# Token shift by transfers within SBUF for six MLP parts, a last sequence that ends in single blocks, and a new order of steps

## The chip, the cores and the metric

The kernel runs on the 8 cores of one Trainium2 chip. Each core computes two of the 16 sequences by itself, with all the weights; no core waits for another. The metric is the device time of the slowest core in microseconds (us). The engines of a core are named as in the profile: PE (TensorE, with PEld for its weight loads), DVE (VectorE), ACT (ScalarE), POOL (GpSimd) and SP (SyncE, which issues DMAs here). Each works through its own queue in order, and semaphores tie the queues together.

## The reference

Input: 16 sequences of 512 tokens with 128 features, float32.

```
x = x + LN(SSD(LN(x)))                    # SSD: a state-space block of one head
y = LN(x)
for layer in 0, 1:
    h = shift(y)                          # features 64..127 come from the token before
    q, k, v = h @ wqkv                    # 8 heads of 64
    q, k = rotary(l2norm(q) * qs), rotary(l2norm(k) * ks)
    y = y + local_attention(q, k, v) @ wo # windows of 64 tokens, each with the one before
    h = LN(shift(y)) * g + b
    a, g = h @ w1 + b1                    # 2 x 341 columns
    y = y + (a * gelu(g)) @ w2 + b2
out = x + LN(y)
```

What matters here is the second `shift`. Token t of the MLP's input has features 0 to 63 of token t and features 64 to 127 of token t - 1, and the layer norm goes over this mixed row.

## The kernel before

Tokens lie on the 128 partitions, so that a sequence is four blocks of 128 tokens (`BLK`), and an MLP part is half a sequence, two blocks (`HB` = 2, `HT` = 256). All the work is cut into some 970 named steps, `(name, sequence z, layer, which block or half)`. `ORDER` is one list of all of them, written out by hand; every engine goes through it and executes the steps that are its own, so that it sets each engine's queue. `BANKS` gives each product its bank of PSUM. `WARM_UPS` says ahead of which PE step how many products of zeros are executed (L617, 128x128 by 128x512 in bf16), which fill time in which PE would stand idle; there are 64. They are executed once the step's bank is free, ahead of its other waits.

Up to some 60 us in, the kernel works on the SSD block and the first projections. From then on the steps of the two sequences and of attention, projections and MLP are mixed, and the PE queue goes from one to the other. The last steps belong to sequence 1, layer 1, whose second MLP part nothing is left to run beside.

An MLP part `(z, layer, h)` has these steps:

- `x_turn` (PE, L702): the part's two blocks of `xres` (tokens after attention) are transposed into PSUM, features on partitions. It waits for `wo_add` of the second block, which adds the attention's output (DVE, L1374).
- `x_lo` (ACT, L913) copies features 0 to 63 into `hM`, `x_hi` (DVE, L1184) copies features 64 to 127 one column to the right. This is the shift: a token is a column here. The last column of a half goes to the next half.
- `turn_h` (PE, L712) transposes `hM` back into PSUM, tokens on partitions.
- `ln_stats` (DVE, L1197 to L1202), `ln_rstd` (POOL, L1411) and `ln_apply` (DVE, L1215) normalize it into `hn`. `resid_bias` (POOL, L1438) adds b2 to the tokens beside them.
- `turn_hn` (PE, L718), `ln_affine` (ACT, L985, two writes) and `hn_rest` (DVE, L1178) make the two float32r parts of the transposed rows.
- `up` (PE, L730 to L732, 6 products), `gelu` (ACT, L996) and `gate` (DVE, L1265), three times, once for each chunk of the 341 columns; `down` (PE, L741) and `resid` (DVE, L1273).
- In layer 1 there follow `ln_stats`, `ln_rstd`, `ln_apply` of the kind "out" and `store`, the transfer of the result.

The counts that the waits ask for follow the list `STEPS`, in which a part's steps stand before the next part's. Steps of one name are therefore executed in that list's order: `ln_stats` of a part always comes after the output's `ln_stats` of the part before it.

SP's queue holds the transfers: the loads, then `v_shift` and `v_next`, which copy 64 partitions of V to other partitions of SBUF for the windows (L582, L589), and the stores (L594).

## Time and profile before

| what | value |
|---|---|
| time, median of 3 runs (lowest to highest) | 229.19 us (228.97 to 229.21) |
| time of the profiled execution | 229.04 us |
| its span (first to last instruction, slowest core) | 227.0 us |
| spans of the eight cores | 225.2 to 227.0 us |
| PE busy | 210.9 us (93%), 2109 products |
| ACT, DVE, POOL busy | 175.7 (77%), 172.3 (76%), 145.7 us (64%) |
| chain that ended last | PE 51%, DVE 22%, issue 11%, ACT 10%, POOL 4% |

The profiled execution took 2.0 us more than its span; this lies around the program. "Busy" PE counts a product from its start to its modelled end, and products overlap, so that a busy PE is not one at its peak. The views that cut the span in windows give each engine's busy time and instructions in it, the TensorE clock that was granted as a share of full speed, the mean busy share of the 16 DMA engines and what they moved.

### The profile page before, as it was taken

How to read it: one execution, taken by the hardware profiler on the slowest of the kernel's cores; microseconds unless marked ns; L12 is line 12 of the kernel's file. 1: busy time of each engine (PE TensorE's matmuls, PEld its weight loads, DVE VectorE, ACT ScalarE, POOL GpSimd, SP SyncE). 2: the span in 40 equal slices, each digit the busy share in tenths (PEclk: the TensorE clock that was granted, in tenths of full speed). 3: DMA queues.
4: the chain of work that ended last, by engine and by line, in shares of the span. 5: the costliest groups of instructions: out<-in, count | busy, mean ns of one | idle time of the engine just before them, and what ended most of it. 6: DMA issues, size and time to landing. Idle time of an engine off the chain costs nothing.

```text
span 227.0 us, 6278 instructions; the slowest of 8 cores (225.2 to 227.0 us)
## 1 busy us (share of the span) xinstructions
PE 210.9 (93%) x2109; PEld 170.5 (75%) x2109; DVE 172.3 (76%) x481; ACT 175.7 (77%) x546; POOL 145.7 (64%) x156
## 2 busy tenths in 40 slices
PE   8999999999999999999989989999989999998780
PEld 2686656677788898879879878998878988778360
DVE  6868999999989887696588699458796664824534
ACT  2457345798899999969999799899999979793220
POOL 0415357979899999986838559967599465530501
PEclk9969999999999999999999999999999999999998
DMA  5890022310021002110011022021110000100000
GB/s 154 257 246 26 3 75 95 84 29 3 1 66 30 3 0 51 26 25 0 3 26 23 3 49 69 3 49 23 39 36 3 3 3 4 46 23 3 23 0 23
DMA packets 7649, 9.25 MB, mean 41 GB/s; under 512 B 776, under 2 KB 5442, under 8 KB 7618
## 3 DMA queue, kind: packets, MB, share of 16 engines
q1 hardware_dynamic: 7460, 8.79, 14.7%
q8 instruction: 17, 0.28, 0.5%
q14 instruction: 14, 0.11, 0.2%
q10 hardware_dynamic: 158, 0.07, 0.1%
HBM read 4.66 MB, written 0.52 MB: 23 GB/s over the span
## 4 chain that ended last, share of the span: by engine, by line
PE 51%; DVE 22%; issue 11%; ACT 10%; POOL 4%; POOLq 0%; DVEq 0%; ACTq 0%
PE shared L902 5%; PE shared L893 5%; PE shared L879 4%; ACT probs L1088 4%; PE shared L763 4%; PE shared L872 4%; PE shared L617 3%; PE shared L741 3%; PE shared L610 3%; PE shared L611 3%; PE shared L612 3%; PE shared L730 2%; DVE ss L1301 2%; DVE rs L1293 2%; POOL probs L1452 2%
## 5 line engine op out<-in xcount | busy, mean ns | idle before, releaser
L1088 ACT ACTIVATE probs<-shared,nmx 128x128 f32<-128x128 f32 x128 | 45.5, 378 | 5.5 <-DVE nmx L1358 5.2
L1452 POOL TENSOR_TENSOR probs<-probs,rl 128x512 f32<-128x512 f32 x32 | 33.9, 1062 | 22.0 <-DVE rl L1365 19.5
L1446 POOL TENSOR_TENSOR rot<-rot,rs 128x512 f32<-128x512 f32 x32 | 41.3, 1295 | 1.5 <-DVE rs L1293 1.5
L1470 POOL TENSOR_TENSOR rot<-rot,rnorm 128x512 f32<-128x512 f32 x32 | 33.6, 1053 | 5.4 <-ACT rnorm L1012 4.7
L872 PE MATMUL shared<-kT,qT 64*64 64x128 f32 x512 | 30.7, 269 | 0.0
L872 PEld LDWEIGHTS shared<-kT,qT 64*64 64x64 f32 x512 | 28.0, 133 | 1.9
L1088 ACT ACTIVATION_READ_ACCUMULATOR probs<-shared,nmx 128x1 f32 x128 | 27.7, 216 | 0.0
L1292 DVE TENSOR_TENSOR rot<-shared,tab_c 128x512 f32<-128x512 f32 x32 | 21.8, 681 | 4.6 <-PE shared L763 2.4
L1411 POOL TENSOR_TENSOR rstd<-veps,minus_half 128x2 f32<-128x2 f32 x12 | 8.4, 702 | 26.2 <-DVE veps L1202 26.0
L610 PE MATMUL shared<-wqkv_hi,hT_hi 128*128 128x512 f32 x48 | 22.6, 471 | 0.4 <-issue 0.3
L617 PE MATMUL shared<-zeros_h 128*128 128x512 bf16 x64 | 20.9, 432 | 1.5 <-DVE zeros_h L1375 1.0
L1004 ACT ACTIVATE sq<-shared 128x512 f32<-128x512 f32 x32 | 19.0, 600 | 3.9 <-PE shared L612 2.9
L1358 DVE TENSOR_REDUCE nmx<-shared 128x4 f32<-128x512 f32 x32 | 21.8, 680 | 0.1
L1293 DVE TENSOR_TENSOR rs<-shared,tab_s 128x512 f32<-128x512 f32 x32 | 21.7, 680 | 0.0
L1265 DVE SCALAR_TENSOR_TENSOR uT<-shared,pars,gates 128x256 f32<-128x256 f32 (+1 forms) x24 | 11.1, 479 | 12.1 <-ACT gates L996 11.8
L879 PE MATMUL shared<-cst,probs 128*128 128x128 f32 x128 | 19.5, 276 | 0.7 <-POOL probs L1452 0.7
L1301 DVE TENSOR_REDUCE ss<-sq 128x16 f32<-128x1024 f32 x16 | 19.3, 1207 | 0.0
L763 PE MATMUL shared<-cst,rot 128*128 128x128 f32 x128 | 18.9, 276 | 0.4 <-POOL rot L1470 0.2
L913 ACT ACTIVATE probsT<-shared 128x512 f32<-128x512 f32 x32 | 18.9, 606 | 0.3 <-PE shared L879 0.3
L612 PE MATMUL shared<-wqkv_hi,hT_lo 128*128 128x512 f32 x48 | 18.9, 395 | 0.0
L611 PE MATMUL shared<-wqkv_lo,hT_hi 128*128 128x512 f32 x48 | 18.9, 394 | 0.0
L893 PE MATMUL shared<-probsT,v_even 128*64 128x64 f32 x256 | 16.6, 228 | 0.6 <-ACT probsT L913 0.4
(160 smaller groups left out, 547.6 us busy)
## 6 DMA issues: line engine op xcount, KB each, us to landing
v_even<-v_odd SPq DMA_DIRECT2D x28, 128.0 KB, 2.3
wqkv_s<-in_L_ffn_wqkv_dram SPq DMA_DIRECT2D x2, 768.0 KB, 5.6
w_s<-in_L_ffn_w_dram SPq DMA_DIRECT2D x2, 341.0 KB
xin<-in_L_attn_x_dram SPq DMA_DIRECT2D x2, 256.0 KB, 4.5
ropes<-const_dram SPq DMA_DIRECT2D x1, 512.0 KB, 4.1
wo_s<-in_L_ffn_wo_dram SPq DMA_DIRECT2D x2, 256.0 KB, 5.7
out_dram<-xnew SPq DMA_DIRECT2D x4, 128.0 KB, 1.9
cst<-const_dram SPq DMA_DIRECT2D x2, 192.0 KB, 3.9
```

Of the source, the lines that this page charges most:

```text
L610: mm(to, hT_hi[z][:, of], w_hi, start=True, stop=False)
L611: mm(to, hT_hi[z][:, of], w_lo, start=False, stop=False)
L617: mm(to, zeros_h[:, 0, :], zeros_h[:, :, :].to_broadcast([P, 4, P]), start=True, stop=True)
L763: last = turn(to[:, c * P:(c + 1) * P], rot[:, n % 2, a, c * P:(c + 1) * P], ident)
L872: last = mm(to[WIN * b:WIN * (b + 1), h * P:(h + 1) * P], qT[z][r:r + DH, h, lo:lo + WIN], keys, start=False, stop=h == 3, skip_group_chec ...
L879: last = turn(to[:, h * P:(h + 1) * P], probs[:, (n - 1) % 2, h, :], ident)
L893: last = mm(to[g * DH:(g + 1) * DH, c * P + row:c * P + row + WIN], values[:, m, 2 * c + g, :], probsT[:, g, c, row:row + WIN], start=True ...
L1088: last = activation(probs[:, (n - 1) % 2, h, :], bank("scores", z, layer, arg)[:, h * P:(h + 1) * P], ACT.Exp, bias=nmx[:, (n - 1) % 2, h: ...
L1293: v.tensor_tensor(o, swapped[:, :, ::-1, :], signed.unsqueeze(1).to_broadcast([P, HEADS, 2, hf]), ALU.mult).then_inc(s_rope, 1)
L1446: g.tensor_tensor(rot[:, slot, a, :], rot[:, slot, a, :], rs[:, slot, a, :], ALU.add).then_inc(s_rope_add, 1)
L1452: g.tensor_tensor(pair, pair, rl[:, (n - 1) % 2, :].unsqueeze(2).to_broadcast([P, 4, P]), ALU.mult).then_inc(s_p_norm, 1)
L1470: g.tensor_tensor(x, x, scale, ALU.mult).then_inc(s_qk_scale, 1)
```

## The change

`LAST` is sequence 1 of layer 1. `pieces` gives each MLP part its blocks; the last sequence's second half becomes two parts of one block each. In the six other parts (both sequences in layer 0, sequence 0 in layer 1, two halves each) `x_turn`, `x_lo`, `x_hi` and `turn_h` are gone. A step `x_shift` of SP writes the shifted tokens into a new tile `xsh`, by three transfers within SBUF, and `ln_stats` and `ln_apply` read them from there and no longer from PSUM.

```diff
+LAST = (1, 1)
+def pieces(z, layer):
+    return ((0, 1), (2,), (3,)) if (z, layer) in (LAST, (LAST[0], "out")) else ((0, 1), (2, 3))
 def mlp_steps(z, layer, h):
-    s = [(n, z, layer, h) for n in ("x_turn", "x_lo", "x_hi", "resid_bias", "turn_h", "ln_stats", "ln_rstd", "ln_apply",
-                                    "turn_hn", "ln_affine", "hn_rest")]
+    s = [(n, z, layer, h) for n in
+         (("x_turn", "x_lo", "x_hi", "resid_bias", "turn_h") if (z, layer) == LAST else ("x_shift", "resid_bias"))
+         + ("ln_stats", "ln_rstd", "ln_apply", "turn_hn", "ln_affine", "hn_rest")]
...
-        hM = [sb(f"hM{z}", [P, T]) for z in range(2)]
+        hM = sb("hM", [P, T])
+        xsh = sb("xsh", [P, BLK, D])
...
+                    elif name == "x_shift":
+                        blocks = span(z, layer, arg)
+                        on = slice(blocks.start + 1, min(BLK, blocks.stop + 1))
+                        sp.wait_ge(s_wo_add, count.after("wo_add", z, layer, blocks.stop - 1))
+                        sp.wait_ge(s_ln_apply, count.nth("ln_apply", count.after("ln_apply", z, layer, arg) - 2))
+                        if arg == 0:
+                            sp.wait_ge(s_ln_apply, count.nth("ln_apply", count.after("ln_apply", z, layer, 0) - 1))
+                        sp.dma_start(xsh[1:P, blocks, D // 2:D], xres[z][0:P - 1, blocks, D // 2:D]).then_inc(s_x_shift, 16)
+                        sp.dma_start(xsh[0:1, on, D // 2:D],
+                                     xres[z][P - 1:P, on.start - 1:on.stop - 1, D // 2:D]).then_inc(s_x_shift, 16)
+                        sp.dma_start(xsh[:, blocks, 0:D // 2], xres[z][:, blocks, 0:D // 2]).then_inc(s_x_shift, 16)
...
                         else:
-                            dve.wait_ge(s_turn_h, count.after("turn_h", z, layer, h))
-                            src = bank("turn_h", z, layer, h)[:, 0:HT].rearrange("p (m d) -> p m d", m=HB)
-                        for k in range(HB):
+                            dve.wait_ge(s_x_shift, N_SHIFT * count.after("x_shift", z, layer, arg))
+                            src = xsh[:, blocks, :]
+                        for k in range(wide):
                             ins = v.bn_stats(stats[:, n % 2, k, :], src[:, k, :])
...
+                        wide = P * len(pieces(z, layer)[h])
                         for n_side, side in enumerate((1, 0)):
-                            part = to[:, n_side * HT:(n_side + 1) * HT]
+                            part = to[:, n_side * HT:n_side * HT + wide]
                             w_hi, w_lo = w1_hi[layer][:, side, of], w1_lo[layer][:, side, of]
-                            mm(part, w_hi, hnT_hi[:, :], start=True, stop=False)
+                            mm(part, w_hi, hnT_hi[:, 0:wide], start=True, stop=False)
...
```

The other steps of an MLP part take `wide` in the same way, the number of blocks of the part (`ln_affine`, `hn_rest`, `gelu`, `gate`, `down`, `resid`, `resid_bias`, the output's steps and `store`, of which there are five now). `ORDER` and `BANKS` are new as a whole, and `WARM_UPS` holds 78 products:

```diff
-    ("wx_turn", 0, 0, 0): 15, ("turn_xn", 0, 0, 0): 1, ("ssd_tok", 0, 0, 0): 1, ("turn_xn", 1, 0, 0): 1,
...
-    ("turn_hn", 1, 1, 1): 13, ("down", 1, 1, 1): 2}
+    ("wx_turn", 0, 0, 0): 18, ("turn_xn", 0, 0, 1): 1, ("ssd_tok", 0, 0, 0): 1, ("ssd_g", 0, 0, 1): 1,
+    ("ssd_tok", 1, 0, 0): 1, ("ssd_off", 0, 0, 0): 1, ("ssd_tok", 1, 0, 1): 2, ("rows", 0, 0, 0): 2,
+    ("ssd_seg", 1, 0, 0): 1, ("ssd_seg", 1, 0, 1): 2, ("ssd_bc", 1, 0, 1): 1, ("ssd_g", 1, 0, 0): 4,
...
+    ("turn_p", 0, 1, (3, 0)): 1, ("wo", 1, 1, 2): 3, ("turn_p", 1, 1, (3, 0)): 1, ("turn_h", 1, 1, 1): 2,
+    ("wo", 1, 1, 3): 2, ("turn_hn", 1, 1, 1): 2, ("turn_h", 1, 1, 2): 3, ("down", 1, 1, 1): 2,
+    ("turn_hn", 1, 1, 2): 12, ("up", 1, 1, (2, 0)): 2, ("down", 1, 1, 2): 1}
```

In the new order the PE queue has these steps between the `wo` that completes a part and the `turn_hn` of that part. Part (0, 1, 1): `turn_k`, `turn_q`, `scores`, `turn_p` twice, `scores`, `pv`, `scores`. Part (1, 0, 1): `turn_p`, `proj_v`, `turn_x`, `scores`, `turn_p`, `turn_q`, `proj`, `turn_k`, `proj`, `pv`, `proj`, `turn_q`. The other four have 12 to 15 such steps there. The end of the queues, from the last block's `pv` on, reads:

```
PE    pv 3, wo 3, turn_hn 1, x_turn 2, turn_h 2, up 1 (three), down 1, turn_hn 2, up 2 (three), down 2
DVE   resid 0, ln_stats out 0, ln_stats 1, ln_apply out 0, ln_apply 1, wo_add 3, x_hi 2, hn_rest 1,
      gate 1 (three), resid 1, ln_stats out 1, ln_stats 2, ln_apply out 1, ln_apply 2, hn_rest 2,
      gate 2 (three), resid 2, ln_stats out 2, ln_apply out 2
ACT   o_evac 3, ln_affine 1, x_lo 2, gelu 1 (three), ln_affine 2, gelu 2 (three)
```

The number is the block for `pv`, `wo`, `wo_add` and the part for the rest: part 1 is block 2 and part 2 is block 3. Before, the PE queue ended in `pv 3`, `down 0`, `wo 3`, `x_turn 1`, `turn_h 1`, `turn_hn 1`, `up 1` (three), `down 1`, with one part of two blocks.

## Rows read from the trace of the kernel before

**Rows 1.** Cores: span and mean granted TensorE clock.

```profile
core 0: 227.0 us, clock 0.988
core 1: 225.7 us, clock 0.995
```

**Rows 2.** Windows: length, busy (instructions) of PE, PEld, DVE, ACT, POOL; clock; DMA share; GB/s.

```profile
20.00:60.00 40.00, 38.29 (x294) 27.16 (x296) 39.04 (x113) 27.30 (x87) 28.66 (x33) 1.00 0.15 41
60.00:209.00 149.00, 144.36 (x1684) 125.41 (x1680) 110.39 (x268) 135.94 (x421) 108.01 (x107) 1.00 0.10 23
```

**Rows 3.** Windows: four microseconds of the SSD block.

```profile
13.00:17.00 4.00, 4.00 (x19) 3.53 (x20) 2.04 (x9) 1.66 (x8) 0.60 (x2) 0.57 0.91 243
```

**Rows 4.** The chain that ended last, in time order: start, us, what.

```profile
0.99 6.10 PE shared L617 x15
94.46 0.44 PE shared L763 x4
...
179.88 0.87 PE shared L872 x16
180.75 1.08 PE shared L893 x32
```

**Rows 5.** Groups by line and form: out<-in, shapes, count | busy, mean ns | idle before.

```profile
L702 PE MATMUL shared<-cst,xres 128*128 128x128 f32 x16 | 3.2, 281 | 0.4 <-issue 0.4
L913 ACT ACTIVATE hM<-shared 64x256 f32<-64x256 f32 x8 | 3.0, 375 | 2.8 <-PE shared L702 2.8
L1184 DVE COPY hM<-shared 64x256 f32<-64x256 f32 x4 | 1.7, 430 | 0.3 <-PE shared L702 0.2
```

**Rows 6.** DMA issues (KB each, us to landing), and the source lines of two issues (duration min/median/max).

```profile
v_even<-v_odd SPq DMA_DIRECT2D x28, 128.0 KB, 2.3
...
L567 SPq DMA_DIRECT2D w_s<-in_L_ffn_w_dram x2: 602/642/682, 10.2 to 12.5; - x2
...
L569 SPq DMA_DIRECT2D w_s<-in_L_ffn_w_dram x2: 872/1000/1127, 10.9 to 13.1; - x2
```

**Rows 7.** Windows: a load in long rows, then two of the V transfers.

```profile
34.00:35.50 1.50, 1.50 (x9) 0.86 (x7) 1.47 (x3) 0.73 (x3) 1.50 (x3) 1.00 0.64 266
39.00:40.00 1.00, 1.00 (x7) 0.53 (x6) 0.97 (x3) 0.71 (x2) 0.92 (x2) 1.00 0.89 205
```

**Rows 8.** Time line of PE around part (0, 1, 1): start, us, line.

```profile
178.49 1.06 PE L902 MATMUL shared<-wo_s,oT 128*128 128x128 f32 x8
...
186.56 0.41 PE L718 MATMUL shared<-cst,hn 128*128 128x128 f32 x2
```

**Rows 9.** Time line of the end of the span.

```profile
206.59 0.60 ACT L913 ACTIVATE oT<-shared 128x512 f32<-128x512 f32 x1 [0.62 <-PE shared L893]
208.08 1.06 PE L902 MATMUL shared<-wo_s,oT 128*128 128x128 f32 x8
211.20 2.97 PE L617 MATMUL shared<-zeros_h 128*128 128x512 bf16 x13
213.33 0.72 DVE L1215 TENSOR_SCALAR hn<-shared,mv,rstd 128x128 f32<-128x128 f32 x2
216.21 0.36 PE L730 MATMUL shared<-hnT_hi,w_hi 128*128 128x256 f32 x1 [1.66 <-DVE hnT_lo L1178]
218.63 0.47 ACT L996 ACTIVATE gates<-shared,pars 85x256 f32<-85x256 f32 x1 [0.23 <-PE shared L732]
219.75 1.57 PE L741 MATMUL shared<-w_s,uT 128*128 128x128 f32 x12 [0.18 <-DVE uT L1265]
221.37 0.42 DVE L1273 TENSOR_TENSOR xres<-shared,xb 128x256 f32<-128x256 f32 x1 [1.76 <-PE shared L741]
224.77 0.37 SPq L594 DMA_DIRECT2D out_dram<-xnew  x1
```

**Rows 10.** Groups by line and form with one block as operand.

```profile
L1088 ACT ACTIVATE probs<-shared,nmx 128x128 f32<-128x128 f32 x128 | 45.5, 378 | 5.5 <-DVE nmx L1358 5.2
L1374 DVE TENSOR_TENSOR xres<-xnew,shared 128x128 f32<-128x128 f32 x8 | 2.2, 281 | 2.2 <-PE shared L902 2.2
```

More of the change, by code:

```diff
@@ L153 @@
          + [s for z, layer in PAIRS for s in attention_steps(z, layer)]
-         + [s for z, layer in PAIRS for h in range(2)
+         + [s for z, layer in PAIRS for h in range(len(pieces(z, layer)))
             for s in mlp_steps(z, layer, h) + (output_steps(z, h) if layer == 1 else [])]
@@ L396, in bank, with span @@
             return shared[:, BANKS[TILES.index((name, z, layer, arg))], :]
+        def span(z, layer, h):
+            of = pieces(z, layer)[h]
+            return slice(of[0], of[-1] + 1)
+        N_STORE = sum(s[0] == "store" for s in STEPS)
         N_SSD = sum(s[0] == "sn_apply" for s in STEPS)
@@ L458, in build @@
         s_store = semaphore("s_store")
+        s_x_shift = semaphore("s_x_shift")
         s_x_turn = semaphore("s_x_turn")
@@ L716, in section @@
                         pe.wait_ge(s_ln_apply, count.after("ln_apply", z, layer, arg))
-                        for k in range(HB):
+                        for k in range(len(pieces(z, layer)[arg])):
                             last = turn(to[:, k * P:(k + 1) * P], hn[:, k, :], ident)
@@ L738, in section @@
                         pe.wait_ge(s_gate, count.after("gate", z, layer, (h, CHUNKS - 1)))
-                        for k in range(HB):
+                        for k in range(len(pieces(z, layer)[h])):
                             for j, size in enumerate(SIZES):
@@ L1189, in section @@
+                        wide = blocks.stop - blocks.start
                         dve.wait_ge(s_ln_apply, count.nth("ln_apply", n - 2))
                         if layer == "out":
-                            dve.wait_ge(s_resid, count.after("resid", z, 1, h))
-                            src = xres[z][:, HB * h:HB * (h + 1), :]
-                        else:
-                            dve.wait_ge(s_turn_h, count.after("turn_h", z, layer, h))
-                            src = bank("turn_h", z, layer, h)[:, 0:HT].rearrange("p (m d) -> p m d", m=HB)
@@ L1196, in section @@
-                        for k in range(HB):
+                            dve.wait_ge(s_resid, count.after("resid", z, 1, arg))
+                            src = xres[z][:, blocks, :]
+                        elif (z, layer) == LAST:
+                            dve.wait_ge(s_turn_h, count.after("turn_h", z, layer, arg))
+                            src = bank("turn_h", z, layer, arg)[:, 0:P * wide].rearrange("p (m d) -> p m d", m=wide)
+                        else:
+                            dve.wait_ge(s_x_shift, N_SHIFT * count.after("x_shift", z, layer, arg))
+                            src = xsh[:, blocks, :]
@@ L1211, in section @@
                         else:
                             dve.wait_ge(s_turn_hn, count.so_far("turn_hn"))
-                            src, dst = bank("turn_h", z, layer, h)[:, 0:HT].rearrange("p (m d) -> p m d", m=HB), hn
-                        for k in range(HB):
+                            dst = hn
+                            if (z, layer) == LAST:
+                                src = bank("turn_h", z, layer, arg)[:, 0:P * wide].rearrange("p (m d) -> p m d", m=wide)
+                            else:
+                                dve.wait_ge(s_sn_apply, N_SSD)
+                                src = xsh[:, blocks, :]
@@ L1215, in section @@
+                        for k in range(wide):
                             last = v.tensor_scalar(dst[:, k, :], src[:, k, :], mv[:, n % 2, k, 0:1],
@@ L1218, in section @@
                             link(last)
-                            dve.wait_ge(s_x1_shift, count.after("x1_shift", z, 0, h))
-                            last = v.tensor_tensor(dst, xin[z][:, half, :], dst, ALU.add)
+                            dve.wait_ge(s_x1_shift, count.after("x1_shift", z, 0, blocks.start // HB))
+                            last = v.tensor_tensor(dst, xin[z][:, blocks, :], dst, ALU.add)
                         last.then_inc(s_ln_apply, 1)
```

98 lines of the change are left out of this document (53 added, 45 removed), and 103 rows, old and new, of tables (BANKS, ORDER).

## The prediction

> **What bounds the kernel now.** I read the cores first. The slowest one spans 227.0 us, and most lie 1.3 to 1.8 us below it; the slow ones had the lower mean clock [rows 1]. The windows show why. In the SSD block, core 0 ran 4 us at a mean granted clock of 0.57, that is mostly at 1.2 of 2.4 GHz, although PE was busy throughout [rows 3]: its products there are small and far apart. Core 1 has no such stretch. It costs the slowest core about 227.0 - 225.6 = 1.4 us.
>
> Then I read which engine is full. From 20 to 60 us it is DVE, 39.04 of 40 us. From 60 to 209 us it is PE, 144.4 of 149 us, with ACT at 91% and DVE at 74% [rows 2]. After 209.14 us, where the last `wo` ends [rows 9], no attention is left, and the time is one chain of latencies through PE, ACT, DVE, POOL and a store, 17.9 us to the end of the span. A removed step counts in the middle if it is PE's, at the end if it lies on the chain.
>
> **The four steps that go, in six parts.** PE loses 2 + 2 transposes in each, 24 in all. Four transposes in a row take 0.44 us, 0.11 each [rows 4] (the 281 ns of one product is its latency, overlapped by the next [rows 5]). 24 x 0.11 = 2.6 us off an engine that is full: **-2.6**. ACT loses 6 x 0.375 = 2.3 us and DVE 6 x 0.43 = 2.6 us [rows 5]; both have free time beside PE, and I count nothing. The ends of the term are -2.6 and 0, the latter if the time saved on PE turns into idle time ahead of another wait.
>
> **The transfers that come.** An `x_shift` moves three pieces. The first takes 127 partitions of two blocks with 64 features, 254 rows of 256 B, 65 KB. No transfer of the trace has 127 partitions. The V transfers, 128 KB over 64 partitions, land 2.3 us after their issue [rows 6]; at 205 GB/s [rows 7] 0.64 us of it is movement, so about 1.65 us is fixed. From below: if 65 KB spread over 16 engines, 1.65 + 0.3, and two more issues of 0.37 us like the store's [rows 9]: 2.7 us. From above: one engine carries all. It moved 205 / (16 x 0.89) = 14.4 GB/s between places of SBUF and 266 / (16 x 0.64) = 26 GB/s in the load with long rows [rows 7], so 4.5 or 2.5 us, and landing after 6.2 or 4.2 us, with the other two pieces behind up to 7.2. The nearest row is L569: 85 partitions and 42 KB took 1.0 us to issue, while L567, 128 partitions and 128 KB, took 0.64 [rows 6]. A number of partitions that 16 doesn't divide is treated unlike, and 127 has no divisor at all. I take **5.2 us**, the middle of the one-engine cases.
>
> The Trainium skill states this as a rule: in "DMA: Bandwidth & Descriptors", section "Why a DMA increments its semaphore by 16 and not by 1", a transfer is split over the largest number up to 16 that divides its slowest dimension, and 127 partitions go to one engine. By that page the first piece is serial and the low end of 2.7 us is out; by the V rows alone it would be possible. The row of L569 leans to the page, and shows no engine.
>
> What waits: `ln_stats` stands in DVE's queue, and behind it `smax`, `rope` and `gate` of the other sequence; on SP the next `v_shift` stands behind the three issues. The chain from the end of `wo` to `turn_hn` is 0.3 (`wo_add`) + 5.2 + 1.0 (stats of two blocks) + 0.75 (power on POOL) + 0.75 (apply [rows 9]) = 8.0 us. What covers it on PE: for part (0, 1, 1) four turns of 0.44, three `scores` of 1.2 (179.55 to 180.75) and a `pv` of 1.08, 6.4 us by [rows 4], stretched as in before, where the same way took 186.56 - 179.55 = 7.0 us [rows 8] for some 6.3 us of steps: 7.0 us. PE stands 1.0 us. For part (1, 0, 1) there are five turns (2.2), four projections of three 512-column products at 0.21 to 0.23 (2.8), `scores`, `pv` and a `turn_x` (2.5) and a product of zeros, 7.7 us, stretched to 8.5: enough. The other four have more. For the DVE queue standing at its head I add 0.4: **+1.4**. Ends: 0 (landing by 4 us) and, at 7.2 us, 3.0 and 1.5 at these two parts and some 0.4 at each other one, +6.
>
> **Three more products ahead of `wx_turn`.** The first 15 took 6.10 us, 0.41 each, at 1.2 GHz [rows 4]; 13 late ones took 2.97 us, 0.23 each [rows 9]. Three more cost 0.7 to 1.2 us if PE gates there, and DVE's full stretch behind them passes it on. I take the low end less what other waits hide: **+0.6**, ends 0 and 1.2.
>
> **The clock in the SSD block.** Up to 17 us the new order holds 22 zero products instead of 18, and the steps lie otherwise. I expect that the stretch at 1.2 GHz goes on every core: **-1.4**; the other end is 0, or a stretch elsewhere.
>
> **The end in single blocks.** Count from the end of `wo` 3. New order: `wo_add`, `x_turn`, `x_lo` behind `ln_affine` 1 in ACT's queue, `turn_h` 2: to 2.1 us (before 2.2). But then `ln_stats` 2 is queued on DVE behind `resid` 1 and `ln_stats` out 1, so the chain goes through part 1: three `up` of 6 products at 0.11 (weights of 128 columns still load, as in a transpose [rows 4], though half the columns stream) 2.1, `gelu` 0.42, `gate` 0.4, `down` 0.95, `resid` 0.3: 6.3 us. Two stats of one block 1.3, the second power 0.8, apply 0.4: 8.8 us, where before `hn` was done at 214.05 - 209.14 = 4.9. From there on one block saves, per step, two blocks against one: `down` 0.78 of 1.57 [rows 9], gates, evacuations and adds 0.1 to 0.15 each (0.47 against 0.378 on ACT, 0.42 against 0.281 on DVE [rows 9, 10]), ten of them 1.25, the output's stats and apply 0.6: 2.6 of 13.0 us, 10.4 left. Sum 19.2 against 17.9, +1.3. Further, `wo` 3 directly follows `pv` 3 and stands for the `o_evac` of 0.60 us [rows 9] that `down` 0 used to cover, +0.7. Against it, the single block's matmuls may stream in half the time (6 `up` x 6 x 0.05 = -1.8). I take **+1.1**, ends -0.7 and +2.0. The 12 zero products ahead of `turn_hn` 2 take 12 x 0.23 = 2.8 us beside 3 us of that wait and gate nothing as long as they run at 2.4 GHz.
>
> **Sum.** -2.6 + 1.4 + 0.6 - 1.4 + 1.1 = -0.9 us on the profiled 229.04, 228.1; the median of the runs lies 0.15 above that execution: **228.2 us**. The rest of the new order I value at 0, ends -1 and +1: 4.6 us of PE idle time from 60 to 209 us [rows 2] is all that it could find.
>
> **Rivals.** *The single engine decides* (slower). The landing is 7.2 us; at `turn_hn` (0, 1, 1) and (1, 0, 1) PE stands 4.5 us, more by DVE's queue, +6 for the +1.4: 232.8 us. For it: 254 short rows one after another, and 7.0 us of cover against 10 us of chain. Against it: four of six parts have room. It turns the sign above a landing of about 6 us. *The clock still falls somewhere* (slower): the whole -1.4 goes, 229.6, and where three products more delay the start and the end is at its dear end, 230.5. *All covered*: landing by 4 us, the end at 0, clock at full speed: -2.6 + 0.6 - 1.4 - 0.5 = -3.9, 225.3; half of that way is 226.5. For it: PE has the fewer steps and ACT and DVE more room. *Nothing arrives*: the 2.6 us become idle time ahead of the exp chain, and the rest cancels, 229.2 us; the change of tile does what it says, but off the path.
>
> **How the numbers follow.** A difference of 0.2% (0.46 us) is about what a measurement of this kernel can tell from none. Chances: the forecast (227.4 to 229.0) 0.38, single engine 0.14, clock 0.19, all covered 0.20, nothing 0.09. Faster: 0.20 and two thirds of the forecast, 0.46; same: a fifth of it, the nothing case and little of the clock case, 0.18; slower 0.36. The likeliest case's own range is 227.4 to 229.0. The range that leaves out a tenth on either side is 225.7 to 231.8.
>
> **What would show it.** Right: 24 transposes fewer from 60 to 209 us and that stretch shorter by 1 to 2 us; DVE's `stats<-xsh` waits for the DMA at two to four parts, longest at (0, 1, 1); landing 4.5 to 6 us; no core at 0.57 in the SSD block, spans within 1 us; from `wo` 3 to the end 18.5 to 19.5 us. Wrong: a landing under 3.5 or over 6.5 us, a clock fall in the first 60 us, or an end shorter than 17.9 us.

## The result and the profile after

The changed kernel takes 263.46 us, median of four runs (262.4 to 267.57), where the kernel before takes 229.2 us beside it: a ratio of 1.148, with a 95% interval of 1.142 to 1.154. It is 34 us slower. The prediction said 228.2 us, and its range ended at 231.8. The profiled execution took 264.43 us, with a span of 262.4 us on its slowest core. For two of the experiments below, `g5_split_zeros` and `h1_before_sbuf`, the time stands "by its ratio", the ratio times the time before, since runs in a slower state of the chip shift their medians and are left out of the ratio.

The cores come first, as in [rows 1]. Before, they lay within 1.8 us of each other; now they lie 10 us apart, all at a lower mean clock.

```profile
core 2: 262.4 us, clock 0.908
core 3: 252.3 us, clock 0.945
```

The windows of core 2 answer [rows 2, 3]. The columns are length, busy time (instructions) of PE, PEld, DVE, ACT and POOL, clock, DMA share and GB/s.

```profile
13.00:17.00 4.00, 3.30 (x25) 2.71 (x24) 2.43 (x12) 3.05 (x12) 1.06 (x4) 1.00 0.99 280
17.00:20.00 3.00, 2.17 (x14) 1.29 (x12) 2.87 (x5) 1.80 (x6) 2.59 (x3) 1.00 0.31 95
20.00:24.00 4.00, 3.38 (x16) 2.07 (x16) 3.76 (x16) 1.02 (x5) 0.69 (x1) 0.87 0.00 0
24.00:28.00 4.00, 4.00 (x13) 2.70 (x13) 3.43 (x18) 2.04 (x7) 1.41 (x2) 0.50 0.02 4
...
60.00:242.00 182.00, 165.42 (x1690) 138.86 (x1690) 121.35 (x287) 140.33 (x424) 113.70 (x114) 0.91 0.10 23
```

The stretch at a low clock did not go. It moved from 13 to 17 us to the time after 20 us, and from 24 to 28 us the granted clock is 0.50 throughout, that is 1.2 of 2.4 GHz. Five of the eight cores have this stretch; on the three others, which span 252.3 to 252.6 us, the clock from 24 to 28 us is 1.00. And the middle of the kernel, 149 us long before with PE busy for 144.4 of them [rows 2], is 182 us long with PE busy for 165.4. PE stands 16.6 us there instead of 4.6, and part of its busy time is slower, at a clock of 0.91.

What it stands for is in the waits of core 2: the instruction, what it waited for, us in total, times, the longest.

```profile
DVE stats L1236 <- DMA xsh<-xres: 17.1, 6, 3.8
```

DVE stands in front of `ln_stats` in all six parts, 2.85 us in the mean. The last of these waits, at part (0, 1, 1), is this on DVE's time line (start, us, what, idle time before it and what ended that):

```profile
212.31 0.49 DVE L1236 BATCH_NORM_STATS2 stats<-xsh 128x6 f32<-128x128 f32 x2 [3.12 <-DMA xsh<-xres]
212.83 0.25 DVE L1239 BATCH_NORM_AGGREGATE mv<-stats 128x2 f32<-128x6 f32 x2
213.11 0.17 DVE L1241 TENSOR_SCALAR veps<-mv 128x2 f32<-128x2 f32 x1
213.19 0.69 DVE L1404 TENSOR_REDUCE nmx<-shared 128x4 f32<-128x512 f32 x1
214.08 0.60 DVE L1259 TENSOR_SCALAR hn<-xsh,mv,rstd 128x128 f32<-128x128 f32 x2 [0.20 <-POOL rstd L1459]
```

PE's time line beside it, the answer to [rows 8]:

```profile
210.64 0.40 PE L893 MATMUL shared<-masks_h,ident_h 64*64 64x512 bf16 x2
214.83 0.66 PE L748 MATMUL shared<-cst,hn 128*128 128x128 f32 x2 [2.92 <-DVE hn L1259]
```

The `nmx` of the other sequence was queued behind the waiting `ln_stats` and ran only at 213.19. No attention step was left for PE, and it stood 2.9 us.

SP's queue at this part shows where the time of the transfer goes (start, us, what), the answer to [rows 6]:

```profile
205.77 0.74 SPq L620 DMA_DIRECT2D xsh<-xres  x1
206.56 2.93 SPq L621 DMA_DIRECT2D xsh<-xres  x1
209.54 0.68 SPq L623 DMA_DIRECT2D xsh<-xres  x1
```

L621 moves one partition, at most 0.5 KB, and its issue takes 2.93 us. In all six parts it takes 2.81 to 2.96 us, and stands behind the 127-partition transfer, which was still on its way. From the first issue to `ln_stats` it is 212.31 - 205.77 = 6.54 us here, and 6.5 to 7.1 us in the six parts. The DMA view of 74 to 80 us, in which the first part's three transfers are issued, says how the long one ran: GB/s in 40 slices. Below them is the queue's line of the view of 77 to 79 us, within that transfer: packets, MB and share of 16 engines.

```profile
GB/s 0 0 0 0 0 0 0 0 0 0 0 0 0 0 0 3 12 19 17 19 17 19 19 17 19 19 17 17 3 7 19 17 19 19 19 19 17 19 19 87
```

```profile
q1 hardware_dynamic: 126, 0.03, 7.5%
```

But for a dip of 0.3 us the data flow at an even 17 to 19 GB/s, and the busy time is 0.075 x 16 = 1.2 of one engine, not of 16: 126 packets of 256 B in 2 us, each beginning 14 ns after the one before and taking 18. 65 KB at 18 GB/s take 3.6 us.

The rule of the Trainium skill that the prediction cited ("DMA: Bandwidth & Descriptors", section "Why a DMA increments its semaphore by 16 and not by 1": 127 partitions go to one engine) is borne out by these rows, with the 1.2 engines beside it.

### The profile page after: what moved, and what is told of

Its sections match the earlier page's. It is cut to its first block, busy times and chain, and to the rows that moved or that the text cites. A ratio compares the mean times of both kernels' runs of the same rounds, so it can differ in the third digit from the quotient of the medians.

```text
span 262.4 us, 6325 instructions; the slowest of 8 cores (252.3 to 262.4 us)
## 1 busy us (share of the span) xinstructions
PE 234.8 (89%) x2117; PEld 186.0 (71%) x2117; DVE 179.0 (68%) x484; ACT 178.3 (68%) x546; POOL 147.6 (56%) x159
## 4 chain that ended last, share of the span: by engine, by line
PE 49%; DVE 19%; issue 11%; SPq 7%; DMA 5%; ACT 5%; POOL 2%; POOLq 0%; DVEq 0%; ACTq 0%
PE shared L651 6%; SPq L621 5%; PE shared L903 5%; DMA xsh<-xres 5%; PE shared L933 5%; PE shared L910 3%; PE shared L644 3%; PE shared L794 3%; PE shared L924 3%; PE shared L646 3%; PE shared L645 3%; DVE ss L1347 2%; PE shared L772 2%; PE shared L893 2%; PE shared L761 2%
## 5 line engine op out<-in xcount | busy, mean ns | idle before, releaser
L903 PE MATMUL shared<-kT,qT 64*64 64x128 f32 x512 | 35.9, 289 | 0.0
L903 PEld LDWEIGHTS shared<-kT,qT 64*64 64x64 f32 x512 | 32.5, 146 | 2.9 <-issue 1.0
L1459 POOL TENSOR_TENSOR rstd<-veps,minus_half 128x2 f32<-128x2 f32 (+1 forms) x14 | 9.1, 656 | 40.4 <-DVE veps L1241 40.2
L651 PE MATMUL shared<-zeros_h 128*128 128x512 bf16 x78 | 26.7, 445 | 2.6 <-DVE zeros_h L1421 1.0
L1037 ACT ACTIVATE sq<-shared 128x512 f32<-128x512 f32 x32 | 19.2, 606 | 10.1 <-PE shared L646 8.8
L644 PE MATMUL shared<-wqkv_hi,hT_hi 128*128 128x512 f32 x48 | 24.4, 508 | 1.3 <-DVE hT_lo L1206 1.1
L910 PE MATMUL shared<-cst,probs 128*128 128x128 f32 x128 | 21.7, 299 | 3.2 <-POOL probs L1501 3.2
L794 PE MATMUL shared<-cst,rot 128*128 128x128 f32 x128 | 20.3, 286 | 3.9 <-POOL rot L1519 3.9
L910 PEld LDWEIGHTS shared<-cst,probs 128*128 128x128 f32 x128 | 16.2, 154 | 7.0 <-issue 3.1
L645 PE MATMUL shared<-wqkv_lo,hT_hi 128*128 128x512 f32 x48 | 20.4, 426 | 0.0
L646 PE MATMUL shared<-wqkv_hi,hT_lo 128*128 128x512 f32 x48 | 20.4, 424 | 0.0
L794 PEld LDWEIGHTS shared<-cst,rot 128*128 128x128 f32 x128 | 15.2, 145 | 7.1 <-DVE rs L1339 3.5
```

The costliest lines, as they stand in the source:

```text
L644: mm(to, hT_hi[z][:, of], w_hi, start=True, stop=False)
L645: mm(to, hT_hi[z][:, of], w_lo, start=False, stop=False)
L646: return mm(to, hT_lo[z][:, of], w_hi, start=False, stop=True)
L651: mm(to, zeros_h[:, 0, :], zeros_h[:, :, :].to_broadcast([P, 4, P]), start=True, stop=True)
L794: last = turn(to[:, c * P:(c + 1) * P], rot[:, n % 2, a, c * P:(c + 1) * P], ident)
L903: last = mm(to[WIN * b:WIN * (b + 1), h * P:(h + 1) * P], qT[z][r:r + DH, h, lo:lo + WIN], keys, start=False, stop=h == 3, skip_group_chec ...
```

## The experiments

The kernels of one group ran on the same chip beside the kernel before, which took 229.05 to 229.23 us there. The groups (e, f, g, h) ran on different chips, so that a difference between two groups is one of their ratios to the kernel before. Where a ratio is given, it has its 95% interval.

### How much the transfers cost, and which part of it

**`e3_noshift`** leaves the transfers out: the layer norm of the six parts, statistics and `ln_apply`, reads `xres`, not shifted.

```
-  dve.wait_ge(s_x_shift, ...);  src = xsh[:, blocks, :]
+  dve.wait_ge(s_wo_add, ...);   src = xres[z][:, blocks, :]
...
```

> The changed kernel without the 18 transfers: the six layer norms read the unshifted tokens (the shift is left out of the computation there), all else as changed. Theory A: 226 to 231 us, no wait at the six stats, since order, single blocks and warm-ups cost about nothing together. Theory B: over 245 us. In between, the difference to before is what the order, the single blocks and the products of zeros cost.

235.2 us, 1.0267 (1.0246 to 1.0287). That lies between the two theories: without the transfers the change still costs 6 us, which the sections on the clock and on the missing transposes take up.

**`e4_unread`** issues the transfers, but only the residual, and on SP the next `x_shift`, wait for them.

> The changed kernel with its 18 transfers issued as they are, but the six layer norms read the unshifted tokens (the shift is left out of the computation there) and only the much later resid waits for the landing. Theory A (DVE's wait for the landing is the cost): within 2 us of the kernel without transfers. Theory C (SP's queue is the cost: the second issue holds it for 3 us, so that the V transfers behind it come late and pv waits): over 240 us, with waits of PE for the V transfers.

235.71 us, 1.0285 (1.0262 to 1.0307). The transfers as such, on SP's queue and the DMA engines, cost 0.5 us, which these intervals do not tell from nothing. The other 27.8 us of 263.5 are waiting for them, with all that follows from it.

**`e1_split`** cuts the transfer of 127 partitions.

```
-  sp.dma_start(xsh[1:P, blocks, 64:], xres[z][0:P-1, blocks, 64:])
+  for lo, hi in ((0, 112), (112, 127)):
+      sp.dma_start(xsh[lo+1:hi+1, blocks, 64:], xres[z][lo:hi, blocks, 64:])
```

> The changed kernel with its 127-partition transfer cut in two, of 112 and of 15 partitions (both numbers have a large divisor up to 16); same result, same order, four issues instead of three per part. Theory A (the one-engine transfer makes DVE wait at six places, PE idles after it, and its clock falls on top): each landing drops from about 6 to about 4.3 us, DVE's wait at the six stats from 2.85 us each to 1.2 or less, stretches at 1.2 GHz mostly go, time 234 to 244 us. Theory B (the new order with its products of zeros is what is slow, whatever the transfer does): time stays above 255 us.

244.29 us, 1.066 (1.057 to 1.075), 19.2 us less than the change. The lines of its `xsh` view, first the two new issues (min/median/max ns), then DVE's idle time and how often:

```profile
L621 SPq DMA_DIRECT2D xsh<-xres x12: 646/821/1520, 76.4 to 189.4; - x12
...
  DMA xsh<-xres: 5.5, 5
```

No issue is held for 2.9 us any more, the way from the first issue to `ln_stats` is 4.5 to 5.1 us, and DVE waits 5.5 us instead of 17.1. The time is 0.3 us over theory A's range and far from theory B. So it was the single engine. One more transfer in the same place costs less than the one engine did.

**`g3_long_last`** keeps the whole transfer and issues it last of the three.

> The kernel after with the three transfers of an x_shift issued in the order row, lower features, 127 partitions, so that no transfer stands behind the long one. Against 263.5. Theory (one engine works through 254 rows of 14 ns, 3.6 us, wherever the transfer stands; the issue held for 2.9 us behind it costs nothing of its own): SP's issues take 0.7 us each and none 2.9, the landing is 1.4 + 1.5 + 3.6 = 6.5 us, about the same, and the time 261 to 267. Rival (the held issue is the loss, since the lower features are issued 3.6 us late): the landing falls below 5 us and the time is 252 to 258.

270.65 us, 7.2 slower than the change. SP's queue in the second of the six parts:

```profile
98.71 0.56 SPq L620 DMA_DIRECT2D xsh<-xres  x1
99.32 1.53 SPq L622 DMA_DIRECT2D xsh<-xres  x1
100.90 0.73 SPq L623 DMA_DIRECT2D xsh<-xres  x1
101.73 3.09 SPq L610 DMA_DIRECT2D v_even<-v_odd  x1
```

The hold stays and moves: now it meets the `v_even` transfer that follows the long one, 2.65 to 3.09 us in five parts. In the other one, the fifth, the next issue comes 4 us later and is not held. The 1.53 us of L622 are this part's alone; in the others it takes 0.65 to 0.69. Holding back a small transfer was not the loss, since what counts is when the long one begins. It begins later, the way to `ln_stats` grows from 6.5-7.1 to 7.6-8.4 us, DVE's wait from 17.1 to 23.2 us, and the time by 7.2 us. Both theories missed the 270 us: the one kept the landing at 6.5 us, but the two issues ahead now come before the long transfer instead of running beside it.

**`f2_old_order_whole`** and **`f1_old_order_split`** put the transfers into the order of the kernel before, with its banks, its 64 zero products and its two halves at the end; `x_shift` stands where `x_turn` stood.

> As the run with the old order and the split transfer, but with the 127-partition transfer whole. Theory: the landing of about 6 us stands against the same cover in six places: 6 x (6 - 2.2) - 2.6 = +20, 249, between 244 and 256, and 13 us or more above its split twin. Rival (the new order is what makes the whole transfer so dear, by placing its readers badly): within 6 us of its split twin.

254.49 us, 1.110 (1.105 to 1.114).

> The order, the banks and the 64 zero products of the kernel before, its two halves at the end; only the six parts that are not the last sequence's get their tokens by x_shift, issued where x_turn stood, with the 127-partition transfer cut into 112 + 15. Theory (the landing time is all that costs): the way from wo_add to ln_stats was about 2.2 us and becomes about 4, so DVE and PE stand up to 1.8 us in six places, less 2.6 us of transposes: 229.2 - 2.6 + 8 = 235, between 231 and 238, with 8 to 12 us of DVE waiting for xsh. Rival (the new order's own loss of 6 us is what remains in the split run, the transfers are nearly covered): 227 to 229, faster than before. Second rival (transfers within SBUF disturb the queues more than the waits show): over 240.

244.31 us, 1.067 (1.064 to 1.070).

The new order, taken with its single blocks and its zero products, adds 9 us to the loss with the whole transfer and nothing with the split one. The two runs are 10.2 us apart, less than the 13 us expected, and `f1_old_order_split` missed its range by 6 us although DVE waits as long as its theory said. That theory started from 229.2 - 2.6 us; `g2_old_order_none` below shows that without any transfer this order takes 234.2. DVE waits 18.4 and 11.3 us for `xsh` in the two. The 11.3 us are more than the 5.5 us of the same transfers in the new order, and four waits hold them all: 6.03, 0.62, 2.04 and 2.60 us, at the first, third, fourth and sixth part. DVE's line of the longest, and the DMA view of 76 to 79 us (packets, MB, share of 16 engines):

```profile
79.28 0.49 DVE L1232 BATCH_NORM_STATS2 stats<-xsh 128x6 f32<-128x128 f32 x2 [6.03 <-DMA xsh<-xres]
```

```profile
q1 hardware_dynamic: 351, 0.20, 28.6%
q8 instruction: 1, 0.02, 3.0%
```

A packet of the queue "instruction" (16 KB) took 3.0% of 16 engines for 3 us, 1.43 us of one engine. At the first and third part, where DVE waited and such a packet began 3.8 to 3.9 us after the first issue, the way from the first issue to `ln_stats` is 6.5 to 6.6 us. At the sixth there is none, and the way is 4.5 us. At the second and fifth part DVE did not wait, so that they say nothing of a landing. At the fourth a packet was under way when the first issue began and was over 0.8 us later; the way is 4.6 us.

The cores of `e1_split` show the same more closely, since they run one program and differ in when the packet comes. At its third part, DVE's line on core 4 and on core 7:

```profile
120.04 0.49 DVE L1238 BATCH_NORM_STATS2 stats<-xsh 128x6 f32<-128x128 f32 x2 [1.40 <-DMA xsh<-xres]
```

```profile
122.53 0.49 DVE L1238 BATCH_NORM_STATS2 stats<-xsh 128x6 f32<-128x128 f32 x2 [0.15 <-DMA xsh<-xres]
```

The first issue was at 114.06 and 117.80 us, so that the way is 6.0 and 4.7 us. On five cores a packet began 3.3 to 3.6 us after the first issue, and the way is 5.7 to 6.0 us; on the other three it began after 1.7, 4.2 and 4.3 us, and the way is 4.6 to 4.7 us. A packet that comes while the last of the split transfers is moving thus goes with a landing 1.0 to 1.4 us later here, and some 2 us in `f1_old_order_split`; at other moments, as in the second part of `e1_split`, it goes with less, from nothing to 0.9 us. No run moved a packet on purpose, so that the cause is likely and not shown.

**`g4_delay8`** places the readers of the split transfer later.

> The order of the kernel before with the 112 + 15 split transfers (that ran 244.3), and the readers placed later: ln_stats of the six parts stands 8 steps later in the order written out (about 1.9 us at 4.2 steps a us), the steps behind it by less and less, resid where it was. Theory (DVE stands at the head of its queue, 11 us in all, and the others wait for DVE): DVE's wait for xsh falls under 4 us and the time by 5 to 8 us, to 236 to 239. Rival (the chain through gelu, down, resid and the next layer's turn_x is what is late, so that placing the norm later moves the wait to PE): DVE's wait falls as much and the time stays over 242.

256.79 us, 1.124 (1.118 to 1.129), 12.5 slower than `f1_old_order_split`. DVE's wait for `xsh` fell from 11.3 to 6.2 us, not under 4, and the time stays over 242 us, as the rival had it. The waits show what is late instead:

```profile
DVE uT L1305 <- ACT gates L1025: 24.0, 15, 3.7
ACT hnT L1014 <- PE shared L744: 21.0, 7, 5.5
...
DVE stats L1232 <- DMA xsh<-xres: 6.2, 2, 4.4
```

In the kernel before, ACT waits 5.2 us in front of `hnT`. The way from `wo` through the norm to the next layer had no slack that this later place could give to the transfer. One other place was tried, not all, so that an order that covers the landing is not ruled out.

### The clock in the SSD block

**`e9_zeros`** fills the gaps of PE after 60 us with 68 zero products.

> The changed kernel with 68 more products of zeros, put where PE stood idle behind the late parts (14.5 us of work at 2.4 GHz). If the fallen clock is a part of the loss of its own, the stretches at 1.2 GHz in the middle go (20 us at half speed on the least disturbed cores, so up to 10 us) and the time falls to 252 to 259 us although PE has more to do. If the clock costs nothing, the time stays at 262 us or rises.

262.6 us, 1.146 (1.142 to 1.150). The mean clock rose from 0.91-0.95 to 0.96-0.98 (0.955 on one core) and nothing was gained. Its fastest cores span 254.9 to 255.4 us, where those of the change span 252.3, and DVE still waits 16.7 us for the transfers. So raising the clock in this way does not pay here. What the higher clock gives back and what 68 products more cost are not told apart by this run.

**`f4_ssd_zeros`** is `e3_noshift` with nine zero products more, where PE stands in the SSD block.

```
-  ("ssd_off", 0, 0, 0): 1,
+  ("ssd_off", 0, 0, 0): 8, ("ssd_y", 0, 0, 0): 2,
```

> The kernel after without its transfers (the six parts read the tokens without the shift, so the output differs) and with 9 more zero products of 512 columns: 7 ahead of ssd_off (0,0,0), where PE stood 1.8 us at 18.4 to 20.3 us, and 2 ahead of ssd_y (0,0,0), where it stood 0.5 us at 15.7. Against the 235.2 us of the same kernel without them. Theory (the gap lets the clock fall to 1.2 GHz from 17 to 27 us on six of eight cores, which costs 3.8 us): no core shows the stretch and the time is 231.4 to 232.2. Rival (the clock falls because of the long row of weight-bound small products, not of the gaps): the stretch stays, 235 to 236. Rival (the clock is mended but something else in the SSD block sets the pace): the stretch is gone and the time stays over 234.

231.2 us, 1.009 (1.007 to 1.011), 4.0 less than `e3_noshift`. PE's time line of `e3_noshift` on core 2 shows the gap of 1.46 us ahead of `ssd_off`:

```profile
18.41 0.39 PE L638 MATMUL shared<-zeros_h 128*128 128x512 bf16 x1
20.26 0.48 PE L864 MATMUL shared<-St,CT 64*128 64x128 f32 x2 [1.46 <-DVE y L1375]
```

The window of 24 to 28 us on core 2, first without the nine products, then with them:

```profile
24.00:28.00 4.00, 4.00 (x12) 2.17 (x11) 3.43 (x19) 1.53 (x6) 1.41 (x2) 0.50 0.02 4
```

```profile
24.00:28.00 4.00, 4.00 (x26) 2.78 (x25) 3.40 (x18) 3.14 (x12) 1.47 (x3) 1.00 0.00 0
```

26 products instead of 12 in the same 4 us. The fall was on six of eight cores of `e3_noshift` (spans of 231.9 to 232.4 us, against 228.4 and 228.3 on the two others) and is on none here (227.2 to 228.8). The new order had made a gap of 1.5 us in front of `ssd_off` (0, 0, 0), and on six cores the clock then fell to its lower level for 10 us, beginning between 21 and 23 us. All eight cores of `e3_noshift` have the gap; on the two without a fall it ends 0.3 us or more later (20.85 and 20.93 us, against 20.12 to 20.60). Why these two were spared is not shown. Shown is that the fall goes when this gap and the one of 0.5 us ahead of `ssd_y` are filled.

**`g5_split_zeros`** puts the nine products and the split transfer together.

> The kernel after with the 112 + 15 split transfers (244.3 alone) and with 9 more zero products at ssd_off (0,0,0) and ssd_y (0,0,0) (worth 4.0 us without the transfers). Theory (the two causes are apart and their sizes add): 263.5 - 19.2 - 4.0 = 240.3, between 239.5 and 241.2, and no core below 0.95 of the clock before 28 us. Rival (the late start at 1.2 GHz was hidden behind the waits for the transfers): 243 to 245.

By its ratio of 1.050 (1.044 to 1.056) 240.6 us, and the sum of the two was 240.3. Within the interval of 1.4 us to either side, the causes add.

### The end in single blocks

**`f3_halves_end`** is `e3_noshift` with the last sequence's end in two halves.

> The kernel after without its transfers (layer norm and residual of the six parts read the tokens without the shift, so the output differs), with the last sequence's end in two halves again: the steps of the single block 2 now do blocks 2 and 3, those of block 3 are gone, the zero products stay. Against the 235.2 us of the same kernel with single blocks. Theory (the single blocks cost about the forecast +1.1): 233.9 to 234.4. Rival (the end in single blocks gains, as its purpose would be, up to 2 us): 236 to 237. Rival (it costs the whole 2.9 us by which undisturbed cores lost against before): 232.3.

234.14 us against 235.2, or 1.022 (1.017 to 1.027) against 1.027 (1.025 to 1.029). By that the single blocks cost some 1.1 us, as forecast, but the two intervals together leave room from nothing to 2 us. In the change itself the trace of core 3 agrees. Its `wo` 3:

```profile
232.19 1.13 PE L933 MATMUL shared<-wo_s,oT 128*128 128x128 f32 x8 [0.25 <-ACT oT L944]
```

From its end, 233.32, to the end of the span are 19.0 us, where it was 17.9 before [rows 9] and 18.5 to 19.5 were forecast. The wait for `o_evac`, put at 0.7 us, is 0.25 us here.

### What the missing transposes bring

**`g2_old_order_none`** is the kernel before without `x_turn`, `x_lo`, `x_hi` and `turn_h` in the six parts, and without transfers: the norm reads `xres`.

> The order, banks, zero products and two-halves end of the kernel before; the six parts have neither the four old steps nor any transfer: layer norm and residual read the tokens without the shift as soon as wo_add is done, so the output differs. It shows what the missing transposes are worth at most. Theory (PE is full, so 24 transposes of 0.11 us count in full, and the way from wo_add to the norm is 2 us shorter besides): 226.0 to 226.9, 2.3 to 3.2 us under before. Rival (the time saved turns into idle time ahead of other waits; the loss of 2.9 us on undisturbed cores of the new order without transfers is part of this): 228.8 to 229.6.

234.23 us, 1.022 (1.020 to 1.025). Fewer steps on PE, ACT and DVE, a shorter way to the norm, and 5 us slower. Both theories fall. The groups by line and form show what changed (shapes, count | busy, mean ns). `hn` in the kernel before, and in this one:

```profile
L1215 DVE TENSOR_SCALAR hn<-shared,mv,rstd 128x128 f32<-128x128 f32 x16 | 5.8, 403 | 0.2 <-POOL rstd L1411 0.2
```

```profile
L1240 DVE TENSOR_SCALAR hn<-xres,mv,rstd 128x128 f32<-128x128 f32 x12 | 10.1, 878 | 0.7 <-POOL rstd L1440 0.7
L1240 DVE TENSOR_SCALAR hn<-shared,mv,rstd 128x128 f32<-128x128 f32 x4 | 1.4, 403 | 0.0
```

The same instruction on the same size takes 403 ns from the PSUM tile and 878 ns from SBUF.

**`h1_before_sbuf`** does this one thing to the kernel before and leaves all its transposes and copies in.

```
   src, dst = bank("turn_h", z, layer, h)[...], hn
+  if (z, layer) != (1, 1):
+      src = xres[z][:, HB * h:HB * (h + 1), :]
```

> The kernel before with all its transposes and copies; only the source of ln_apply (hn) in the six parts is xres in SBUF instead of the turn_h tile in PSUM, so the tokens are not shifted there and the output differs. Without the transposes the old order ran 234.2 and not 226.6, and there this instruction took 337 to 1840 ns, each long one ending with an instruction of POOL, where from PSUM it takes 403. Theory (read from SBUF, the instruction waits until the running POOL instruction is over, on the chain to turn_hn): mean over 700 ns, single ones up to 1.8 us, and the time 232 to 235 with all the transposes in place. Rival (the old order without transposes is slow for another reason, PE or DVE having their steps at the wrong moment): the mean stays near 340 ns, the time 228.9 to 229.5.

By its ratio of 1.030 (1.027 to 1.033) 235.9 us, 0.9 over the theory's range: **6.9 us for the place from which twelve instructions read**. The time lines of DVE and POOL on core 2 show how:

```profile
99.99 0.68 DVE L1361 TENSOR_REDUCE nmx<-shared 128x4 f32<-128x512 f32 x1
100.59 2.35 DVE L1218 TENSOR_SCALAR hn<-xres,mv,rstd 128x128 f32<-128x128 f32 x2
102.86 1.21 DVE L1304 TENSOR_REDUCE ss<-sq 128x16 f32<-128x1024 f32 x1
...
99.59 2.04 POOL L1473 TENSOR_TENSOR rot<-rot,rnorm 128x512 f32<-128x512 f32 x2
101.59 1.26 POOL L1449 TENSOR_TENSOR rot<-rot,rs 128x512 f32<-128x512 f32 x1
```

The twelve have a mean of 795 ns there. These two, which take 0.34 us each alone, take 2.35 us. The second ends at 102.94, 0.09 us after POOL's `rot` of 1.26 us. The reductions on either side of them are as long as ever. Of the twelve, eight take 0.65 to 1.38 us, and each of these ends 0.08 to 0.09 us after an instruction of POOL; the other four take 334 to 340 ns. The twelve are 12 x (795 - 403) = 4.7 us longer than from PSUM, and PE waits 5.9 us for `hn` in front of `turn_hn` on the slowest core, where it was 1.8 before.

The Trainium skill has the rule, in "SBUF — State Buffer", section "Who interferes with whom": DVE and GpSimd share one pair of SBUF ports; a `tensor_scalar` between places of SBUF may take it, and it is a lock, so that the one who comes second blocks until the other's instruction is over. By that rule `hn` from PSUM is safe and `hn` from SBUF is not, and this case's traces agree: 399 to 414 ns against 330 to 1840 ns, and the next run, in which nothing of POOL stands beside it, at most 347 ns.

**`h2_old_none_hold`** gives `g2_old_order_none` a wait on POOL: after a part's power it waits for that part's `ln_apply`, so that nothing of POOL runs beside it.

```
+  pool.wait_ge(s_ln_apply, count.after("ln_apply", z, layer, arg))
```

> The old order without the four steps and without transfers (234.2; its output differs, the tokens are not shifted), and POOL, after the power of a part, waits for that part's ln_apply before its next instruction, so that no POOL instruction runs beside it. Theory (the wait on POOL's instruction hides the gain of the missing transposes): ln_apply falls to 340 ns each, the time to 226.5 to 229, POOL losing 0.9 us six times where it has room. Rival (POOL has no room there: rope and probs wait for it): ln_apply falls as much and the time stays over 231.

231.32 us, 1.009 (1.008 to 1.011), 2.9 less. Its `hn` group:

```profile
L1240 DVE TENSOR_SCALAR hn<-xres,mv,rstd 128x128 f32<-128x128 f32 x12 | 3.6, 339 | 0.7 <-POOL rstd L1440 0.7
```

The instruction is back at 339 ns, which shows that POOL was the cause of its length. The time is still 2.1 us over before, as the rival had it: POOL now waits for `hn` itself, and four of the cores run at 0.976 to 0.983 of the clock; those at 0.995 and more span 226.3 and 226.6 us, 0.6 and 0.9 over core 1 of before, which had that clock [rows 1].

**`h3_zeros_hold`** and **`h5_split_zeros_hold`** do the same to the changed order.

> The kernel after without transfers and with the 9 zero products in the SSD block (231.2; output differs, the tokens are not shifted), and POOL held in the same way. Theory: ln_apply falls from 536 to 340 ns, and as single ones of 1 us and more stood on the chain, the time falls by 1 to 2 us, to 229.2 to 230.2. Rival (after 60 us another wait is due at the same moment): within 0.4 us of 231.2.

238.42 us, 1.041 (1.039 to 1.043), 7.2 slower than `f4_ssd_zeros`.

> The kernel after, computing the whole, with the three mends together: 112 + 15 split transfers, 9 zero products in the SSD block (240.5 with these two), and POOL held until ln_apply. Theory (the sizes add): 238.5 to 240, and still over before by 9 to 11 us, since a split x_shift lands 4.5 us after its first issue, 3.2 us of which are the four issues on SP. Rival (the landing shifts ln_apply to where POOL is idle anyway): 240.3 to 241.

245.64 us, 1.072 (1.069 to 1.075), 5.1 slower than `g5_split_zeros`. In both `hn` is at 339 ns and in both the hold costs far more than it frees, which neither of their expectations had. POOL's waits of `h3_zeros_hold` show where; `f4_ssd_zeros` has none of these:

```profile
POOL rot L1508 <- DVE hn L1246: 2.6, 2, 1.3
POOL probs L1490 <- DVE hn L1246: 2.3, 1, 2.3
POOL rot L1484 <- DVE hn L1246: 1.7, 1, 1.7
```

`ln_apply` stands several instructions behind the power in DVE's queue there, and POOL's `probs` and `rot`, which belong to the attention, are held until then. In this order a wait on POOL is dearer than the lock that it avoids.

No version tried beats the kernel before.

## Why the prediction was wrong, step by step

The 34.3 us between 229.2 and 263.5 come apart as follows. To 231.2 us (`f4_ssd_zeros`): order, single blocks, transposes and the place of `hn`'s source, +2.0. (The kernel before has a fall of the clock on its slowest cores, 1.4 us by the prediction's reading, and `f4_ssd_zeros` has none. Without that help the four cost some 3.4: its cores span 227.2 to 228.8 us, those of before without the fall 225.2 to 226.0.) To 235.2: the clock's fall in the SSD block, +4.0. To 235.7: the transfers being there, +0.5. To 244.3: waiting for the split transfers, +8.6. To 263.5: the 127 partitions on one engine, +19.2.

**The four steps that go, -2.6.** Right as far as it went, and short of a second half. With `hn` read from SBUF in both, the kernel with the steps takes 235.9 us and the one without 234.2: -1.7, within the ends of -2.6 and 0. A step that failed is that the part was costed as steps that vanish, with no row for the step that stays and changes its source. Moving `hn`'s source from PSUM to SBUF costs 6.9 us in the old order, more than the transposes ever took. In the changed kernel the same group has a mean of 607 ns, 12 x (607 - 403) = 2.4 us; what that costs in the new order was not tried by itself. The row that could have warned: POOL is busy 108 of 149 us [rows 2], and `hn` would be read from SBUF beside that.

**The transfers, +1.4: this step failed by 27 us, and it alone takes the time out of the range.** The landing was forecast at 5.2 us, with 7.2 as its end; the way from the first issue to the reader was 6.5 to 7.1. That it would be one engine was right, and its rate, 18 GB/s, lies between the two bounds of 14.4 and 26. By the prediction's own sum a landing of 7.2 us was worth +6, so that its size explains little of the miss. What failed is the cover. I set 8.0 us of chain against 7.0 us of PE steps at the tightest part and wrote of the other four parts that they "have more". DVE waited at all six, 2.3 to 3.8 us each. The cover was counted on PE, in the trace of before, whereas the wait stands on DVE, at a place in its queue that the new order sets; and with DVE standing, the PE steps that were to be the cover had no input, as the `nmx` at 213.19 us shows. The 0.4 us that I added for DVE's queue standing at its head was the term that mattered. Measured: 17.1 us of DVE's wait cost 27.8 us, the first 5.5 us of it 8.6 (`e1_split`), and 6.1 more in `g3_long_last` 7.2. So each us that DVE stands went with a loss of 0.9 us (`f1_old_order_split`: 10.1 us over `g2_old_order_none` for 11.3) to 1.7 us (`e1_split` to the change: 19.2 for 11.6). The clause "four of six parts have room" was wrong in the old order too, where the whole transfer costs 20.3 us over `g2_old_order_none`.

**Three more zero products, +0.6.** They were not tried by themselves. On the cores of the change that had no fall of the clock, the first projection starts at 30.0 to 30.3 us, and before, on cores 1 to 3, at 29.6 to 30.3, so that about nothing is left of them by then.

**The clock, -1.4: the wrong sign.** The new fall cost 4.0 us over no fall at all, which beside the 1.4 us of the old one is about +2.6 over before. I counted the zero products of the new order, 22 for 18, and did not ask where PE would stand. One wait of 1.5 us in front of `ssd_off` undid them, on most cores instead of two.

**The end in single blocks, +1.1:** 1.1 us in the trace behind `wo` 3, and 1.1 us by `f3_halves_end`, whose interval reaches from nothing to 2 us. That the terms inside it (+1.3, +0.7 and up to -1.8) were each right is not shown, and the 0.7 was 0.25.

**The order, 0.** Not separable from the transposes and `hn`'s source; together with them and the single blocks it is the +2.0 above.

**The rivals.** "The single engine decides" named the place and the mechanism and turned the sign at a landing of about 6 us, which held. Its price, +6, was made with the same count of cover and fell short by 22 us of the 28 measured. "The clock still falls" was right too and stopped at +0.4 to +1.3, because its worst case was that the stretch stays as it was, not that it grows, from 3.4 us on two cores to 10 us on most. The range failed because all its ends rested on one count of cover that no end of the range put in question.

## What to carry to other kernels

When a copy through an engine is replaced by a DMA, look up on which engine the reader waits and what is queued behind it there, and price the landing in full at every place, unless that very queue has other work ready; cover counted on another engine is none. Cut a transfer of 127 partitions into 112 and 15; its single engine alone cost 19 us here, in six places. And when the source of a DVE `tensor_scalar` moves from PSUM to SBUF, its time is no longer its own: price it with the longest instruction that POOL may be running. A product of zeros belongs where PE stands; count where it will stand, not how many products there are.

## What was not expected of the hardware

- An issue of SP behind a transfer of 254 rows on one engine is held for 2.65 to 3.2 us when it follows directly, whatever it moves; with the long transfer last, the next transfer of another kind is held instead (`g3_long_last`).
- `tensor_scalar` of 128x128 f32 to SBUF: 399 to 414 ns from PSUM in every trace read here; from SBUF 330 to 347 ns alone and up to 1840 ns beside POOL (`g2_old_order_none`), where each long one ends 0.08 to 0.09 us after an instruction of POOL.
- Packets of the queue "instruction" of 16 KB take 0.9 to 1.7 us of one DMA engine each, some 7 to 23 us apart. One that came while the last of the split transfers was moving went with a landing 1.0 to 1.4 us later in the third part of `e1_split` and 2 us in `f1_old_order_split`; at other moments with less or nothing.
- With the gaps filled by zero products and the mean clock at 0.96 to 0.98 in place of 0.91 to 0.95, the change was not faster (`e9_zeros`). In the SSD block, nine products in two gaps kept the clock up and brought 4.0 us (`f4_ssd_zeros`).
